# The last output tile stored as two halves of 64 rows, from two queues

### What is the reference?

```python
def reference(x, adj, K, W):                   # x (8, 1024, 256), adj (8, 1024, 1024), float32
    t = einsum('bnm,bmf->bnf', adj, x)
    out = relu(einsum('bnf,fd->bnd', t, K))    # K (256, 256)
    x = layernorm(x + out * mask)              # mask: rows of x that are not all zero
    deg = sum(adj, axis=-1, keepdims=True)
    agg = einsum('bij,bjf->bif', adj, x) / maximum(deg, 1e-6)
    out = relu(einsum('bnf,of->bno', concatenate([x, agg], axis=2), W))   # W (256, 512)
    return layernorm(x + out)
```

### What does the change do?

The last piece leaves the list of stores. In its place SP stores rows 0 to 63 of tile 7, and ScalarE's instruction stream, after its last square root, waits for the same count and issues the store of rows 64 to 127. SP's last wait is for five completions in place of four.

```diff
-        STORES = [(0, T // 2), (T // 2, T - 2), (T - 2, T - 1), (T - 1, T)]
+        STORES = [(0, T // 2), (T // 2, T - 2), (T - 2, T - 1)]
...
             for first, end in STORES:
                 sp.wait_ge(out_ready, end)
                 sp.dma_start(out[:, first:end], res[:, first:end]).then_inc(stored, 16)
-            sp.wait_ge(stored, 16 * len(STORES))
+            sp.wait_ge(out_ready, T)
+            sp.dma_start(out[0:P // 2, T - 1], res[0:P // 2, T - 1]).then_inc(stored, 16)
+            sp.wait_ge(stored, 16 * (len(STORES) + 2))
...
+            def store_half():
+                act.wait_ge(out_ready, T)
+                act.dma_start(out[P // 2:P, T - 1], res[P // 2:P, T - 1]).then_inc(stored, 16)
+
...
             root(1, 7)
+            store_half()
```

### What does the profiler show before the change?

The page is one execution under the profiler, slowest core; times in us unless marked ns, Lnnn a source line. Parts: engine busy times, 40 slices in busy tenths (PEclk is TensorE's granted clock), DMA queues, the critical chain, the costliest instruction groups (busy, mean ns, idle before and its releaser), DMA issues.

```text
span 72.9 us, 1604 instructions; the slowest of 8 cores (72.0 to 72.9 us)
## 1 busy us (share of the span) xinstructions
PE 65.9 (90%) x571; PEld 52.5 (72%) x571; DVE 53.6 (73%) x175; ACT 35.5 (49%) x83; POOL 20.0 (27%) x35
## 2 busy tenths in 40 slices
PE   4995899999999999999999999999999999999400
PEld 3663899888888888568587556676479888899300
DVE  0009758999899989999799997350224999999950
ACT  5209284999762599972267454551512022311110
POOL 5122640060936237469727041300000000000000
PEclk9999999999999999999999999999999999999999
DMA  0698899999999940040030230613000000028322
GB/s 0 186 240 261 290 310 319 301 312 373 344 310 364 298 55 4 4 80 1 0 72 15 59 70 9 123 27 66 0 0 0 0 9 0 0 90 202 142 74 72
DMA packets 7095, 9.27 MB, mean 127 GB/s; under 512 B 4656, under 2 KB 4912, under 8 KB 6960
## 3 DMA queue, kind: packets, MB, share of 16 engines
q1 hardware_dynamic: 6544, 9.05, 41.4%
q10 hardware_dynamic: 544, 0.13, 3.1%
HBM read 7.08 MB, written 1.05 MB: 111 GB/s over the span
## 4 chain that ended last, share of the span: by engine, by line
PE 53%; DVE 23%; POOL 7%; DMA 6%; issue 6%; ACT 1%; SPq 1%; DVEq 0%; POOLq 0%
DVE adj_l L720 7%; DMA k_in<-k 6%; PE agg_ps L289 5%; POOL adj_h L201 4%; PE agg_ps L311 4%; PE agg_ps L345 3%; PE agg_ps L344 3%; PE agg_ps L346 3%; PE uz_ps L377 3%; PE uz_ps L384 3%; PE uz_ps L378 3%; PE sum_ps L344 3%; PE sum_ps L346 2%; PE sum_ps L345 2%; DVE pre L733 2%
## 5 line engine op out<-in xcount | busy, mean ns | idle before, releaser
L201 POOL TENSOR_SCALAR adj_h<-adj_in,scale 128x1024 f16<-128x1024 f32 x8 | 10.2, 1282 | 12.2 <-DVE scale L704 12.2
L598 ACT ACTIVATE std<-moments,eps 128x1 f32<-128x1 f32 x16 | 4.7, 292 | 14.2 <-DVE moments L747 14.1
L720 DVE SCALAR_TENSOR_TENSOR adj_l<-adj_in,scale,adj_h 128x1024 f16<-128x1024 f32 x8 | 10.9, 1358 | 0.0
L323 PE MATMUL agg_ps<-y_h,adj_l 128*128 128x257 f16 x56 | 8.7, 274 | 0.0
L311 PE MATMUL agg_ps<-y_h,adj_h 128*128 128x257 f16 x56 | 8.5, 273 | 0.0
L317 PE MATMUL agg_ps<-y_l,adj_h 128*128 128x256 f16 x56 | 8.4, 271 | 0.0
L555 ACT ACTIVATE adj_l<-adj_in 128x1025 bf16<-128x1025 f32 x8 | 8.4, 1048 | 0.1
L206 POOL TENSOR_SCALAR x<-pre,less_mean,rstd 128x256 f32<-128x256 f32 x8 | 5.5, 688 | 9.0 <-DVE rstd L766 6.8
L784 DVE SCALAR_TENSOR_TENSOR z_l<-uz_ps,z_h 128x256 f16<-128x256 f32 x8 | 3.4, 421 | 6.2 <-ACT z_h L613 6.1
L345 PE MATMUL agg_ps<-z_l,adj_h 128*128 128x256 f16 x24 | 6.5, 273 | 0.0
L344 PE MATMUL agg_ps<-z_h,adj_h 128*128 128x256 f16 x24 | 6.5, 273 | 0.0
(11 more groups left out here) (126 smaller groups left out, 164.1 us busy)
## 6 DMA issues: line engine op xcount, KB each, us to landing
adj_in<-adjt SPq DMA_DIRECT2D x8, 512.0 KB, 12.7
xt_in<-xt SPq DMA_DIRECT2D x4, 256.0 KB, 5.3
x_in<-x SPq DMA_DIRECT2D x1, 1024.0 KB, 16.3
w_in<-w SPq DMA_DIRECT2D x1, 512.0 KB, 12.1
out<-res SPq DMA_DIRECT2D x1, 512.0 KB, 4.0
k_in<-k SPq DMA_DIRECT2D x1, 256.0 KB, 4.1
out<-res SPq DMA_DIRECT2D x1, 256.0 KB, 2.5
out<-res SPq DMA_DIRECT2D x2, 128.0 KB, 2.0
```

The costliest lines, as they stand in the source:

```text
L201: nc.gpsimd.tensor_scalar(adj_h[:, i], adj_in[:, i, 0:N], col(scale, i), 1.0, ALU.mult, ALU.mult).then_inc(adjh_ready, 1)
L323: last = nc.tensor.matmul(agg_ps[i % 3][:, 0:F + 1], adj_block(adj_l, i, k), y_h[:, k, 0:F + 1], start=False, stop=(k == T - 1))
L720: nc.vector.scalar_tensor_tensor(adj_l[:, i, 0:N], adj_in[:, i, 0:N], col(scale, i), adj_h[:, i], ALU.mult, ALU.subtract).then_inc(adjl_re ...
```

### How long did it take before?

| | before |
|---|---|
| time, median of 3 | 76.19 us (75.43 to 77.52) |
| profiled execution, its own time | 74.72 us |
| its span, first to last instruction, slowest core | 72.9 us |
| spans of the 8 cores | 72.0 to 72.9 us |
| busy: PE, DVE, ACT, POOL | 90%, 73%, 49%, 27% |
| last PE work | in the 38th of 40 slices |

### What happened to the run time?

The edit cost 3.1% of the run time.

The changed kernel took 78.24 us in the median of 6 executions (76.81 to 78.89), the kernel before 76.35 us (6 executions, 75.23 to 77.52). The ratio is 1.0313, with a 95% interval from 1.0217 to 1.0409: slower. The profiled execution took 78.88 us, with a span of 77.1 us on its slowest core.

A forecast was written before the change was run, and what follows sets the result against it. The prediction took the end to be set by the last tile's VectorE and ScalarE chain, then the last store's issue and mostly fixed landing. It summed 76.19 - 0.1 = 76.1 us, with a range of 75.3 to 77.0 us.

The forecast's parts named there:

- the last chain: VectorE and ScalarE on the last tile, moments through subtraction and scaling, ending at 70.45 us: nothing of it moves.
- an issue of 0.34 us that may halve: Last store's issue: halving it, with work starting from two sides, takes 0.0 to 0.25 us off.
- the fixed cost: Landing of the last store: about 2.0 us for 128 KB, mostly fixed, so its size part is small.
- the strongest way to the other side: Last store: ScalarE's half lands 2.2 us later than SP's would, giving 78.4 us; given little, slower by over 2% 0.07.
- what was put at nothing: Everything ahead of the last store: neither TensorE nor a load has a part, so 76.19 us was taken over unchanged.

### Why was the prediction wrong?

**What was measured, and its cause.** The first comparison gave 78.24 us against 76.35 us, ratio 1.031. About 0.5 us of it is the change: the tail, from the last subtraction to the end, is 2.9 us where it was 2.4 us, on every core. The larger rest, 1.4 us of the 1.9 us between the two medians, lay ahead of the tail, on single cores. In the profiled execution it came from the start of the kernel on the slowest core. There a load landed 5.0 us after its issue where 3.0 to 4.4 us were usual; TensorE was idle for 1.8 us; its granted clock fell to 1.2 GHz until about 15 us; and that core ended some 4 us late. In the other five executions the slowest core had a low mean clock too, 0.948 to 0.969, but they have no trace.

The unchanged kernel showed the same on a core of a second profile (2.25 us idle, clock 0.952, 75.9 us beside 72.8 us of the next). And the clock can fall without a late load: in the profile of the kernel that stores the whole tile from ScalarE's queue, the load landed after 3.9 us and TensorE waited 0.90 us at most, yet the clock was 0.50 from 8 to 10 us, and that core ended 1.3 us after the median one.

Timed once more, the changed kernel had a ratio of 1.0033 (0.9986 to 1.0079), though the medians of all its executions and of all those of before, 76.47 and 75.21 us, lie 1.7% apart. Over all cores of these executions the median span was 0.5 us longer with the change, which is the tail. With eight more warm-up products in both kernels, which keep TensorE busy longer while the first loads land, the medians were 76.46 and 75.88 us, and the median span was again 0.5 us longer.

**Right for the last chain: where the change acts.** The prediction said that nothing of the last chain of VectorE and ScalarE moves, and that only the issue and the landing of the last store can change. Both stores were asked for 0.03 us after the subtraction's end, by a free SP and a free ScalarE.

**Wrong: "an issue of 0.34 us that may halve".** This term, with the landing, was to bring 0.0 to 0.25 us. The issue grew. 64 rows took 0.55 to 0.59 us to issue, from SP alone and from both queues at once; 128 rows took 0.33 to 0.36 us, from either queue, with rows of 512 bytes to 4 KB. The prediction took issue time to go with the bytes or the rows, without a row of the trace for fewer than 128 rows: all four stores before had 128. With the tile halved by columns instead, 64 KB in each half and 128 rows, the tail was 2.6 us. This step alone would not have carried the time out of the range: with the tail as measured, the sum is 76.19 + 0.5 = 76.7 us, and the range was 75.3 to 77.0 us.

**Right, and not used: the fixed cost.** The prediction read 2.0 us in 128 KB as mostly fixed, from 512, 256 and 128 KB. That held: 64 KB in 128 rows landed 1.8 to 2.0 us after its issue on SP's queue, on all cores but one. Two halves can save little of that, and the kernel ends with the later one, which on ScalarE's queue came 0.2 to 0.4 us after SP's in nearly every case. The whole tile from ScalarE's queue landed after 2.0 to 2.1 us on most cores, against 2.0 us on SP's, so the queue alone accounts for some 0.1 us; the rest comes with there being two transfers, and why was not separated. In the medians of the cores the tail is 2.4 us for one transfer, 2.6 us for two of 128 rows and 2.9 us for two of 64 rows. So of the 0.5 us some 0.2 us are for two transfers in place of one and some 0.3 us for the 64 rows. Of these 0.3 us, 0.2 are the longer issue; what makes up the remainder was not separated.

The Trainium skill, in "DMA: Bandwidth & Descriptors", section "Rules for kernel authors", says of two transfers to disjoint halves of the partitions "Don't bother", since both run on the same 16 engines, and advises one transfer of 128 partitions. This case agrees: two halves by rows had a tail of 2.9 us, one transfer of 2.4 us. It also says there that spreading transfers over engines only saves time of the sequencer that issues. The runs agree: with both halves asked for by SP the tail was 3.2 us, from two queues 2.9 us. But each issue of 64 rows took 0.55 us where the one of 128 rows took 0.34 us, so this saving did not bring back what the halving cost.

**Right: the strongest way to the other side was given little.** It was that ScalarE's queue would answer 2.2 us late, as its transpose had (4.6 us). It didn't: its half landed 0.3 us after SP's. A time of 78.4 us was named for it, and 78.24 us was measured, but for another reason: that the two are near is chance.

**Wrong: what was put at nothing, and the range.** This is the larger miss. The sum took over the 76.19 us of before with all that lies ahead of the tail unchanged, on the ground that neither TensorE nor a load has a part in the change, and had no term for a core that is held up in its first 20 us. In the first comparison that term was some 1.4 us. The range, 75.3 to 77.0 us, was argued from three executions of before, 75.43 to 77.52 us, and left out even the top of those. The prediction had no account of that spread of 2.1 us: the slowest of eight cores counts, and one core whose loads come late or whose clock falls at the start sets the time of an execution. Later batches of the unchanged kernel have medians of 75.21, 76.05 and 76.06 us, and single executions from 74.44 to 78.09 us.

**What stays open.** Whether the changed kernel meets this start more often than the kernel before; the cause of the larger part of the first 3% is open to that extent. All six of its first executions had a core at a clock of 0.948 to 0.969. Timed again, 8 of 12 had one at 0.971 or less, against 9 of 23 of the kernel before in the same batch and 20 of 29 in a later one. Below 0.955 it was 6 of 18 executions of the changed kernel and 3 of 52 of the kernel before, which speaks against the change; but they come from several batches, and in the one batch with both it was 2 of 12 and 1 of 23. The kernel with both halves from SP was also 2.9% slower with a tail only 0.8 us longer. No instruction ahead of the last store differs in either, and the pair with more warm-ups leaves no room for a loss of more than a few tenths there beside the tail. But that pair hides just this kind of loss, and an effect on how often it comes was not shown or ruled out. Nor is it shown why the clock falls on one core and not on another with the same waits.

### What carries over to other kernels?

Don't split the last store by rows to shorten a tail of fixed cost: keep all 128 partitions in each transfer, and expect the end to be set by the later of two landings. Before a change of a few tenths of a microsecond is judged on eight cores, look at the span and clock of each core: in both traces that have a core at 0.95, the time tells of a late load at its start and not of the last store. The tail is better read from the traces, where it repeated within 0.3 us on nearly all cores, and the median span of all cores tells more than the slowest.

### What was not expected of the hardware?

- 64 partitions took longer to issue than 128: 0.55 to 0.59 us against 0.33 to 0.36 us, on both queues, for the same 64 KB.
- With TensorE idle for 1.8 to 2.3 us and shorter gaps around it, the granted clock fell to 0.50 for some 7 us, and the core ended 3 to 4 us late. The loss was not caught up, as TensorE is busy nearly throughout from there to 68 us. The Trainium skill, in "TensorE: Matmul & The Clock Gate", section "What's actually happening", names these two levels, 1.2 and 2.4 GHz; the windows agree, with 0.50 and 1.00 in all that don't hold a transition.
- On four cores of the other profiles the clock fell to 0.50 for some 3 us though no wait of TensorE was longer than 0.69 to 0.96 us, and two cores with waits of 1.03 and 1.05 us kept 1.00.
- Eight more warm-up products, which end at 6.0 us on core 0 where 17 ended at 4.9 us, left the median about where it was (75.88 us beside 76.06 us of the kernel before on the same chip) and took away most of the spread: in 12 executions of the kernel before no core had a clock below 0.981, where without them 20 of 29 executions had one at 0.971 or less. The lowest time rose by 0.7 us.
